# The second MLP product as three products of split operands

### What does this kernel compute?

```python
# first layer: linear attention with a convolution, then an MLP with residuals
attn = layer_norm(attn + local, lna_g, lna_b)
h = gelu(attn @ W1 + b1, approximate=False) @ W2 + b2      # W1 128x512, W2 512x128
x = layernorm(x + (attn + h + x))
# second layer: 8 heads of product keys, top 16 of 1024 experts each, gelu(down) * softmax, up
x = layernorm(x + ffn(x))
```

### Which lines change?

`w2` and the gelu's output are each split into an fp32r high part and the low part that is left. The second product of a block becomes three fp32r products: high by high, low weight by high, high weight by low. GpSimd splits `w2` once, early. ScalarE makes the high part of each hidden block with one more activation after the gelu; VectorE makes the low part with one subtraction. There is one set of high and low parts, so the high parts of a chunk wait for the chunk before to be done with them (`u_full`). The split `w2` lives in the buffer of `sel`, which VectorE filled during the setup; GpSimd now fills `sel` after the MLP stage, and TensorE waits for it before the next stage. The loop of GpSimd counts from 0 instead of 1 with the same work in it. `LOOP_ALIGN`, the number of filler instructions on VectorE ahead of its work, goes from 35 to 24.

```diff
+        w2_hi, w2_lo = (sel[:, n * HALF:(n + 1) * HALF].rearrange("p (m e) -> p m e", m=MLPB) for n in range(2))
...
+        h_hi, h_lo = ([d[:, 0:4, :].rearrange("p n e -> p (n e)"), d[:, 4:8, :].rearrange("p n e -> p (n e)"),
+                       b[0][:, CH:2 * CH], b[1][:, CH:2 * CH]] for d, b in ((down_hi, att_hi), (down_lo, att_lo)))
...
+            pool.wait_ge(S["w2_ok"], 1)
+            split_weights(w2, w2_hi, w2_lo)
+            pool.sem_inc(S["w2_split"], 1)
...
+            def make_sel():
+                pool.wait_ge(S["u_full"], 2 + CHUNKS)
+                g.tensor_tensor(sel[:, :].rearrange("p (i j) -> p i j", j=KEYS),
...
                     for m in range(MLPB):
-                        pe.wait_ge(S["m_done"], MLPB + c * MLPB + m + 1)
-                        mm(ps[:, p, :], w2[:, m, :], hmlp[p][:, m, :], start=(m == 0), stop=False)
+                        pe.wait_ge(S["h_hi_ok"], c * MLPB + m + 1)
+                        mm(ps[:, p, :], w2_hi[:, m, :], h_hi[m], start=(m == 0), stop=False)
+                        mm(ps[:, p, :], w2_lo[:, m, :], h_hi[m], start=False, stop=False)
+                        pe.wait_ge(S["h_lo_ok"], c * MLPB + m + 1)
+                        mm(ps[:, p, :], w2_hi[:, m, :], h_lo[m], start=False, stop=False)
...
+            def high_part(c, p, m):
+                act.wait_ge(S["m_done"], MLPB + c * MLPB + m + 1)
+                act.wait_ge(S["u_full"], 2 + c)
+                f(h_hi[m], hmlp[p][:, m, :], ACT.Identity).then_inc(S["h_hi_ok"], 1)
...
                     for m in range(MLPB):
                         act.wait_ge(S["m_full"], c * MLPB + m + 1)
                         f(hmlp[p][:, m, :], ps[:, 4 + m, :], ACT.Gelu, bias=vc("b1", m)).then_inc(S["m_done"], 1)
+                        if m:
+                            high_part(c, p, m - 1)
+                    high_part(c, p, MLPB - 1)
                     act.wait_ge(S["u_full"], 2 + c + 1)
                     f(chunk(uT, c), ps[:, p, :], ACT.Identity, bias=cbias[:, 3:4]).then_inc(S["u_done"], 1)
...
                     v.tensor_tensor(ax_lo[p], ax[p], ax_hi[p].bitcast(F32), ALU.subtract).then_inc(S["ax_ok"], 1)
+                    for m in range(MLPB):
+                        dve.wait_ge(S["h_hi_ok"], c * MLPB + m + 1)
+                        v.tensor_tensor(h_lo[m], hmlp[p][:, m, :], h_hi[m].bitcast(F32),
+                                        ALU.subtract).then_inc(S["h_lo_ok"], 1)
```

More of the change, by code:

```diff
@@ L67 @@
 BIAS_ROWS = 33
-LOOP_ALIGN = 35
+LOOP_ALIGN = 24
 HB = ((1, 2, 4, 5), (2, 3, 4, 5))
@@ L289, in program @@
             "att_hi_ok", "att_lo_ok", "a_hi_ok", "a_lo_ok", "z_full", "zsq_done", "zvar_full", "zvar_ln", "zrs_done",
-            "zvar_used", "a_done", "ax_ok", "m_full", "m_done", "u_full", "u_done",
+            "zvar_used", "a_done", "ax_ok", "sel_ok", "w2_split", "h_hi_ok", "h_lo_ok", "m_full", "m_done", "u_full", "u_done",
             "table_room", "keys_turned", "keyT_ok", "keymat_full", "keymat_ok", "down_turned", "down_hi_ok", "down_ok", "usq_ok", "uvar_full", "var_in", "uvar_ln", "urs_done", "x2_done", "len_ln", "rlen_ok", "xn_done",
@@ L407, in split_weights @@
             def split_weights(whole, hi, lo):
-                step.mark(g.tensor_copy(hi[:, :, :], whole[:, :, :]))
+                step.mark(g.tensor_copy(hi, whole[:, :, :]))
                 step.settle(pool)
-                step.mark(g.tensor_tensor(lo[:, :, :], whole[:, :, :], hi[:, :, :].bitcast(F32), ALU.subtract))
+                step.mark(g.tensor_tensor(lo, whole[:, :, :], hi.bitcast(F32), ALU.subtract))
                 step.settle(pool)
@@ L422, in _ @@
             pool.wait_ge(S["taps_ok"], 1)
-            split_weights(taps, taps_hi, taps_lo)
+            split_weights(taps, taps_hi[:, :, :], taps_lo[:, :, :])
             pool.sem_inc(S["taps_split"], 1)
             pool.wait_ge(S["late_in"], 16 * 3)
-            split_weights(w1, w1_hi, w1_lo)
+            split_weights(w1, w1_hi[:, :, :], w1_lo[:, :, :])
             pool.sem_inc(S["w1_split"], 1)
+            pool.wait_ge(S["w2_ok"], 1)
+            split_weights(w2, w2_hi, w2_lo)
+            pool.sem_inc(S["w2_split"], 1)
             for b in range(B):
@@ L447, in square_u @@
                 g.tensor_tensor(chunk(aT, c), chunk(uT, c), chunk(uT, c), ALU.mult).then_inc(S["usq_ok"], 1)
+            def make_sel():
+                pool.wait_ge(S["u_full"], 2 + CHUNKS)
+                g.tensor_tensor(sel[:, :].rearrange("p (i j) -> p i j", j=KEYS),
+                                selxy[:, 0, :].unsqueeze(2).broadcast_to([P, KEYS, KEYS]),
+                                selxy[:, 1, :].unsqueeze(1).broadcast_to([P, KEYS, KEYS]), ALU.add).then_inc(S["sel_ok"], 1)
+                pool.wait_ge(S["sel_ok"], 1)
             for p in range(2):
                 split_a(p, p)
-            with pool.Fori(1, B) as i:
+            with pool.Fori(0, B - 1) as i:
                 for p in range(2):
-                    split_a(i * 2 + p, p)
-                    square_u(i * 2 + p - 2)
+                    c = i * 2 + p
+                    split_a(c + 2, p)
+                    square_u(c)
             for p in range(2):
                 square_u(CHUNKS - 2 + p)
+            make_sel()
             split_xn(0)
@@ L764, in _ @@
             pe.wait_ge(S["w1_split"], 1)
-            pe.wait_ge(S["w2_ok"], 1)
+            pe.wait_ge(S["w2_split"], 1)
             with pe.Fori(0, B) as i:
@@ L814, in _ @@
             pe.wait_ge(S["keymat_ok"], 1)
+            pe.wait_ge(S["sel_ok"], 1)
             def hidden_blocks(grp, c, p, blocks):
@@ L1304, in later_setup @@
                 v.tensor_tensor(selxy[:, 0, :], ident[:, 0:32], ident[:, 64:96], ALU.add)
[L1305 to L1308, removed]
+                v.tensor_tensor(selxy[:, 1, :], ident[:, 32:64], ident[:, 96:128], ALU.add)
             def conv_setup():
```

### Where does the old version spend its time?

How to read it: one execution, slowest core, us unless ns; L and a number is a source line. 1 busy time by engine, 2 the same in 40 slices (tenths; PEclk the granted TensorE clock), 3 DMA queues, 4 the chain that set the end, 5 groups by cost and what they waited for, 6 DMA issues and landing times.

```text
span 809.2 us, 18606 instructions
## 1 busy us (share of the span) xinstructions
PE 778.9 (96%) x4525; PEld 609.0 (75%) x4525; DVE 647.8 (80%) x3415; ACT 673.2 (83%) x1173; POOL 380.8 (47%) x450
## 2 busy tenths in 40 slices
PE   7999999899697999999999999989999999999997
PEld 4545567565485888888888888867888888888886
DVE  3888878631977999999999999419999999999982
ACT  3776635454988999999999999799999999999995
POOL 0002143253334656565656657326565656565652
PEclk9999999899798999999999999999999999999999
DMA  6000002000000000000000000000000000000000
GB/s 180 1 0 1 1 0 58 1 0 0 10 8 8 2 21 11 10 10 16 13 10 10 10 19 12 14 1 8 11 12 19 10 10 10 13 16 10 6 12 10
DMA packets 23482, 11.60 MB, mean 14 GB/s; under 512 B 2428, under 2 KB 23312, under 8 KB 23440
## 3 DMA queue, kind: packets, MB, share of 16 engines
q1 hardware_dynamic: 23440, 11.11, 5.0%
HBM read 4.81 MB, written 2.10 MB: 9 GB/s over the span
## 4 chain that ended last, share of the span: by engine, by line
PE 83%; DVE 9%; ACT 4%; issue 2%; POOL 1%; DMA 0%; ACTq 0%; DVEq 0%; POOLq 0%
PE ps L557 27%; PE ps L554 12%; PE ps L868 12%; PE ps L874 10%; PE ps L910 7%; PE ps L781 4%; PE ps L820 2%; PE ps L822 2%; PE ps L821 2%; DVE arena L1339 1%; PE ps L773 1%; PE ps L697 1%; PE ps L774 1%; PE ps L775 1%; ACT arena L1188 1%
## 5 line engine op out<-in xcount | busy, mean ns | idle before, releaser
L557 PE MATMUL ps<-ident,arena 128*128 128x128 f32 x1901 | 289.7, 274 | 5.0 <-DMA arena<-in_x 4.6
L1195 ACT ACTIVATE arena<-ps,arena 128x512 f32<-128x512 f32 x384 | 277.4, 722 | 1.2 <-PE ps L874 1.1
L1188 ACT ACTIVATE arena<-ps,arena 128x512 bf16<-128x512 f32 x384 | 274.9, 716 | 1.9 <-PE ps L868 1.2
L557 PEld LDWEIGHTS ps<-ident,arena 128*128 128x128 f32 x1901 | 238.2, 141 | 44.4 <-issue 7.4
L868 PE MATMUL ps<-sel,att_lo 128*128 128x512 f32 x384 | 191.5, 499 | 1.2 <-ACT arena L1195 0.7
L488 POOL TENSOR_TENSOR arena<-arena 128x512 f32<-128x512 f32 x128 | 131.9, 1053 | 104.8 <-DVE arena L1553 100.4
L874 PE MATMUL ps<-arena,neg_ident 128*128 128x512 bf16 x384 | 146.7, 382 | 7.7 <-ACT arena L1188 7.7
L497 POOL TENSOR_TENSOR arena<-arena 128x512 f32<-128x512 f32 x64 | 82.0, 1280 | 102.9 <-DVE arena L1621 102.9
L1621 DVE SCALAR_TENSOR_TENSOR arena<-ps,arena 128x512 f32<-128x512 f32 x128 | 95.7, 748 | 39.0 <-PE ps L554 37.1
L868 PEld LDWEIGHTS ps<-sel,att_lo 128*128 128x128 f32 x384 | 73.1, 190 | 19.4 <-ACT arena L1195 14.2
L910 PEld LDWEIGHTS ps<-up,arena 128*128 128x128 f32 x512 | 76.2, 191 | 7.4 <-DVE arena L1628 1.0
(11 more groups left out here) (203 smaller groups left out, 1338.7 us busy)
## 6 DMA issues: line engine op xcount, KB each, us to landing
arena<-in_x SPq DMA_DIRECT2D x4, 512.0 KB, 5.7
arena<-xnT SPq DMA_DIRECT2D x32, 64.0 KB, 1.9
arena<-x2T SPq DMA_DIRECT2D x32, 64.0 KB, 1.8
out<-arena SPq DMA_DIRECT2D x32, 64.0 KB, 1.5
w<-in_W SPq DMA_DIRECT2D x2, 256.0 KB, 5.7
up<-in_table_up SPq DMA_DIRECT2D x1, 512.0 KB, 6.5
arena<-in_table_down SPq DMA_DIRECT2D x1, 512.0 KB, 3.8
arena<-in_ffn_wq SPq DMA_DIRECT2D x1, 512.0 KB, 5.6
```

The lines of the kernel that those rows point to most:

```text
L557: return mm(dst, src, idn, is_transpose=True, start=start, stop=stop, skip_group_check=True)
L1188: f(pen[n % 2], ps[:, n % RING, :], ACT.Relu, bias=cutb[q][:, h:h + 1], scale=-BIG).then_inc(S["a_pen"], 1)
L1195: f(mexp[n % 2], ps[:, n % RING, :], ACT.Exp, bias=nbias[q][:, h:h + 1]).then_inc(S["a_exp"], 1)
```

### How long did it take before?

| what | value |
|---|---|
| time, median of 3 runs | 806.45 us (805.45 to 810.17) |
| profiled execution, its own time | 810.97 us |
| its span, instructions | 809.2 us, 18606 |
| busy over the span: PE, VectorE, ScalarE, GpSimd | 96%, 80%, 83%, 47% |
| granted TensorE clock, mean over the span | 0.985 |
| chain that ended last, by engine | PE 83%, DVE 9%, ACT 4% |
| share of the second product's line in that chain | 4% (L781) |

### Did it help?

Slower: a run takes 0.99% more time than it did.

The changed kernel took 814.9 us (814.66 to 816.12, 3 runs) against 806.45 us before: a ratio of 1.0099 with a 95% interval of 1.0066 to 1.0133, so 5.3 to 10.7 us slower. The ratio is an estimate over all runs; the two medians are 8.45 us, or 1.05%, apart. The kernel before is itself scattered over 805 to 811 us; its profiled execution, at 810.97 us, lies at the upper end, and that of the changed kernel, at 814.66 us, at its lower end, so the two spans differ by 3.7 us only.

The account below looks back on a forecast made before the run. TensorE bounds the MLP stage before the change, then a serial chain through ScalarE: about 7.1 us a chunk against 6.63, 4 us over eight chunks, less perhaps 0.5 us of setup, about +3.5 us: 810 us, range 802 to 818.

Parts of the forecast that it names:

- no change within 1%: Whole kernel: predicted 810 us, given chance 0.68, against 0.06 for faster and 0.26 for slower by over 1%.
- The sum behind it: Whole kernel: 4 us slower over eight MLP chunks, less perhaps 0.5 us in the setup, about +3.5 us.
- TensorE alone would gain 0.65 us a chunk: MLP stage: twelve fp32r products take 2.8 us, so TensorE alone needs about 5.95 us a chunk against 6.63.
- a serial chain through ScalarE: MLP chunk: gelus and high parts follow serially on ScalarE at 0.5 to 0.6 us each, so no gain is expected.
- The chain's length: MLP chunk: ScalarE's last high part ends about 5.3 us after the last residual product's end.
- its low part costs 0.69 us and 0.2 us of handing over, and three products are left: MLP chunk's end: VectorE's last low part, its handing over and about 0.85 us of products give about 7.1 us.
- All eight chunks were charged alike: MLP stage: +0.5 us for each chunk, 4 us in eight chunks.
- The setup sheds about 0.5 us: Setup: one VectorE operation fewer, worth perhaps 0.5 us.
- the new place of `sel` is off the path: Filling sel in its new place was expected to be off the path.
- The rival: MLP chunks: TensorE's waits of some 1.1 us halve its clock, +20 us, 826 us; slower by over 1% had chance 0.26.

### Why was the prediction right in its direction and short in its size?

The forecast was 810 us, "no change within 1%", in a range of 802 to 818 us; measured were 814.9 us, 1.0099 times the time before. The sum behind it was +3.5 us, the measured difference 8.45 us (5.3 to 10.7 by the interval). So the place was right, and two steps missed. That the change stayed "within 1%" is luck: it is 0.99% by the ratio over all runs and 1.05% between the medians.

The main cause of the slower time is the way of the hidden block's low part: ScalarE's copy, VectorE's subtraction, and TensorE's wait for it in the midst of its ordered products. With the four subtractions and their waits taken out, and all 26 products and all copies kept, the kernel took 809.05 us, 5.9 us less than the changed kernel and 1.0014 (0.9999 to 1.0029) times the kernel before. In the MLP stage this gave back 4.3 us in the first chunk and 3.3 us in the seven after it; 2.4 us of the loss stayed. ScalarE's copies are the second part: with them taken out and the subtractions kept it took 811.95 us, 3 us less than the changed kernel. With the second product alone put back to fp32 it took 807.31 us, the same as the kernel before beside it, so the loss lies in this product and the way of its operands (ratio 0.9985, 0.9961 to 1.001).

- *TensorE alone would gain 0.65 us a chunk, and a serial chain through ScalarE takes that away.* Right. With low parts and their products left out and ScalarE's copies kept, a chunk of only 22 products still took 6.58 us, against 6.63 us before. The chain's length was right too: forecast 5.3 us to the last high part, measured 5.35 us.
- *After the last high part, its low part costs 0.69 us and 0.2 us of handing over, and three products are left: 7.1 us a chunk.* Missed, at 7.50 us. It took the last low part for the wait that ends last. TensorE's last wait was for the second of four, 5.16 us after the chunk's start, and nine products in order stood behind it (165.26 to 167.60, 2.34 us). That low part was late because its own subtraction took 1.34 us instead of 0.69 us, beside GpSimd's square of `uT`. With GpSimd's squares put behind its loop this subtraction took 0.69 us and the chunk 7.25 us; with ScalarE's copies out as well the chunk took 6.30 us. The price of 0.69 us had been read from a subtraction with GpSimd idle.
- *On that sharing.* The Trainium skill, "SBUF — State Buffer", section "Who interferes with whom", says that a VectorE instruction with two SBUF inputs contends with a GpSimd instruction that reads SBUF, and calls the port pair that the two engines share an exclusive lock. The trace agrees: 1101 ns against 680 ns for the subtraction, 1486 ns against 1040 ns for the square, and in the third chunk the second subtraction, begun 0.79 us before the square ended, ended 0.55 us after it.
- *All eight chunks were charged alike, +4 us in all.* Missed. Seven chunks cost +5.7 us (52.23 against 46.51 us), and the first alone +4.3 us: from the start of the last operation of VectorE's normalisation to its last residual product it took 7.21 us against 2.90 us in the run with the fp32 product back. Its low parts stand behind the normalisation and the residual operand in VectorE's order, and TensorE waited 4.00 us for the first of them. With the subtractions taken out it took 2.90 us again. In the profiled execution of the kernel before, that chunk ran partly at the lower clock and took 5.12 us (147.03 to 152.15), so beside that trace its loss looks like 2.1 us only.
- *The setup sheds about 0.5 us, and the new place of `sel` is off the path.* Not contradicted, and not shown either: the run with the fp32 product back kept both and stood at 0.9985 (0.9961 to 1.001), an interval wider than 0.5 us.
- *The rival: TensorE's waits lower its clock in every chunk, 826 us.* It did not come: the granted clock was 1.00 in the chunks after the first, with waits of 0.2 to 0.5 us on TensorE. In the first chunk, after 4.00 us of waiting, it was 0.58: seven product starts took 3.11 us (148.13 to 151.24) where seven at 0.23 us would take 1.6 us, so by this estimate some 1.5 of the chunk's 4.3 us are the clock's.

### What carries over to other kernels?

When a product is split to unload TensorE, price the whole way of the new operands. Look for TensorE's last wait and count every product that stands behind it in order, and take the price of an operation from a row in which the other engines do what they will be doing then. Look at the first pass of a loop by itself: an engine that makes the new operand may still be busy with the stage before. Where two waits limit the same operand, take both out in one run before either is called cheap.

### What did the runs show of the hardware?

The same wait did not always cost the clock. In the first chunk TensorE waited 2.59 us for VectorE in the profiled kernel before and 2.58 us with the fp32 product back; the window behind it had a granted clock of 0.60 in the former and 1.00 in the latter. After the wait of 4.00 us in the changed kernel's first chunk, fp32r products started 0.42 to 0.43 us apart from 148.73 on, and some 0.23 us apart from 151.24 on, the two levels of 1.2 and 2.4 GHz. The Trainium skill, "TensorE: Matmul & The Clock Gate", section "Wait — 56ns, not 53.3ns?", gives 426.7 and 215.7 ns for 512 columns at these levels; the trace agrees at the lower and is some 7% above it at the higher (0.23 us), which decides here.
